# Two expert tiles summed by one-hot products, another bank for the last output projections, and the last gating moved

**Profile.** The page is one execution under the profiler, slowest core; times in us unless marked ns, Lnnn a source line. Parts: engine busy times, 40 slices in busy tenths (PEclk is TensorE's granted clock), DMA queues, the critical chain, the costliest instruction groups (busy, mean ns, idle before and its releaser), DMA issues.

```text
span 332.3 us, 9112 instructions
## 1 busy us (share of the span) xinstructions
PE 297.2 (89%) x3350; PEld 240.9 (72%) x3350; DVE 193.5 (58%) x596; ACT 135.4 (41%) x308; POOL 138.9 (42%) x160
## 2 busy tenths in 40 slices
PE   8999999988969999999969999979868999999920
PEld 3884566776459999999658877754437999999920
DVE  7972644483843444443544998775766565555516
ACT  4132222443637666667143345340023454454400
POOL 4771100050283444322232556764044666665320
PEclk9999999999999999999998999995999999999975
DMA  6845997011269766610300000000028867767127
GB/s 190 135 112 186 415 406 270 0 48 49 67 208 263 247 193 193 192 40 27 108 2 0 10 18 15 14 26 12 12 73 245 252 197 181 212 188 199 61 72 248
DMA packets 23639, 44.75 MB, mean 135 GB/s; under 512 B 4996, under 2 KB 14376, under 8 KB 23608
## 3 DMA queue, kind: packets, MB, share of 16 engines
q1 hardware_dynamic: 16472, 34.22, 32.6%
q0 software_dynamic: 4208, 7.82, 8.7%
q10 hardware_dynamic: 2928, 2.29, 2.2%
HBM read 37.53 MB, written 6.79 MB: 133 GB/s over the span
## 4 chain that ended last, share of the span: by engine, by line
PE 74%; DVE 11%; DMA 8%; issue 3%; ACT 1%; SPq 1%; DVEq 0%; POOL 0%; ACTq 0%; POOLq 0%
PE ps L689 70%; PE ps L692 4%; DMA xg<-xn_rows,gid 2%; DMA w_space<-in_w1a 2%; DMA w2a<-in_low 2%; DMA w2a<-y_rows 1%; DVE ohr L1750 1%; DMA w_space<-in_w1b 1%; DVE w_space L1495 1%; DVE w2a L1489 1%; DMA y_rows<-ys,did 1%; DVE stats L1646 1%; DVE w2b L1482 1%; DVE region L1592 0%; DVE H L1642 0%
## 5 line engine op out<-in xcount | busy, mean ns | idle before, releaser
L689 PE MATMUL ps<-xgT,w_space 64*128 64x128 f32 x1092 | 69.9, 275 | 2.7 <-DMA w_space<-in_w1a 1.6
L689 PEld LDWEIGHTS ps<-xgT,w_space 64*128 64x128 f32 x1092 | 65.5, 188 | 6.2 <-issue 3.7
L689 PE MATMUL ps<-w_space,hT 64*128 64x192 f32 x728 | 67.8, 328 | 0.1
L689 PEld LDWEIGHTS ps<-w_space,hT 64*128 64x128 f32 x728 | 59.1, 188 | 0.5 <-ACT hT L1337 0.2
L621 POOL DMA_INDIRECT y_rows<-ys,did x37 | 36.4, 984 | 55.0 <-DVE ys L1848 54.7
L612 POOL DMA_INDIRECT xg<-xn_rows,gid x38 | 36.9, 972 | 39.8 <-DVE did L1777 25.5
L689 PE MATMUL ps<-ones 128*128 128x512 bf16 x154 | 41.5, 414 | 1.2 <-DVE ones L1466 1.2
L588 POOL TENSOR_TENSOR rstd<-var_eps,mhalf 128x1 f32<-128x1 f32 (+1 forms) x28 | 16.7, 597 | 52.0 <-DVE var_eps L1580 52.0
L1831 DVE COPY xgT<-ps 128x256 f32<-128x256 f32 x38 | 16.1, 424 | 29.8 <-PE ps L692 27.7
L1350 ACT ACTIVATE w_space<-w2b 128x768 f32 x23 | 19.4, 843 | 28.0 <-PE ps L689 18.1
L689 PEld LDWEIGHTS ps<-ones 128*128 128x128 bf16 x154 | 15.6, 107 | 19.6 <-issue 7.2
(11 more groups left out here) (227 smaller groups left out, 463.6 us busy)
## 6 DMA issues: line engine op xcount, KB each, us to landing
w_space<-in_w1b SPq DMA_DIRECT2D x23, 384.0 KB
w_space<-in_w1a SPq DMA_DIRECT2D x15, 576.0 KB, 4.2
w2a<-in_w2a SPq DMA_DIRECT2D x8, 576.0 KB, 7.6
w2b<-in_w2b SPq DMA_DIRECT2D x8, 384.0 KB, 12.8
xn_rows<-xn SPq DMA_DIRECT2D x16, 96.0 KB, 1.6
region<-bn_rows ACTq DMA_DIRECT2D x2, 384.0 KB, 4.7
b2a<-in_b2a SPq DMA_DIRECT2D x1, 768.0 KB, 13.8
y_rows<-ys SPq DMA_DIRECT2D x1, 768.0 KB, 11.2
```

The lines of the kernel that those rows point to most:

```text
L689: return nc.tensor.matmul(o, l, r, start=start, stop=stop)
```

**Timings so far.**

- measured, median of 3: 333.49 us (333.12 to 334.05)
- profiled execution, its own time: 334.31 us
- its span: 332.3 us
- PE busy: 297.2 us, 89%
- DVE busy: 193.5 us, 58%
- ACT busy: 135.4 us, 41%
- POOL busy: 138.9 us, 42%
- mean granted TensorE clock: 0.967
- layer 1 attention, from the last expert tile to the routing: about 160 to 236 us of the span

**Computes.**

```python
def reference(x, ...):
    h = tokens(x)                                  # (4, 256, 192): 1024 rows, 8 tiles of 128
    h = h + spiking_attention(layernorm(h))
    # layer 0 experts: top 1 of 8, gelu, one row of output for each token
    logits = xt @ Ws + bs; probs = softmax(logits)
    routes = argmax(probs); prob_max = max(probs)
    y = gelu(xt @ W1[e] + b1[e]) @ W2[e] + b2[e]    # e = routes, F = 768
    h = h + y * prob_max[:, None]
    # layer 1 attention, 12 heads of 16, on (2, 512, 192)
    q, k, v = silu(x @ Wq), silu(x @ Wk), silu(x @ Wv)
    energy = (q @ k.T) * decay                     # causal, exp(log_slope * distance)
    out = energy @ v
    out = out * sigmoid(x @ Wg1 @ Wg2)
    h = h + layernorm(out @ Wo, ln_w, ln_b)
    # layer 1 experts: top 2 of 8, silu, F = 512
    h = h + combined(layernorm(h))
```

**Modification.** The last two expert tiles (13 and 14) instead of the last one alone go by one-hot products, accumulated in PSUM: sixteen products, two of which run before tile 14 is ready and four behind the first transpose, whose filler of six goes. Tile 13 is no longer stored, and the loads from `y_rows` wait for one store less. Rows from memory are added ahead of those from the products. The two one-hot matrices are built between expert tiles 0 to 2; the first lies in the space of `ohr`. The output projections of tiles 5 to 7 go to the transposes' bank 0 (`XT_BANK`), so that the values of tiles 6 and 7 wait for the statistics of tile 4 at most. VectorE gates the last tile ahead of the sum and statistics of tile 6 (`next_stats`). A filler in the first routing has 21 matmuls, not 17.

```diff
-        ohr = sb("ohr", [P, 2 * T, P], BF16)
+        ohr_all = sb("ohr", [P, T * P])
+        ohr = ohr_all[:, :].bitcast(BF16).rearrange("p (i n) -> p i n", n=P)
...
-        place_of = qm.rearrange("p u a e n -> p (u a e) n")
+        place_of = [ohr_all[:, :].rearrange("p (t n) -> p t n", t=T), qm.rearrange("p u a e n -> p (u a e) n")]
...
+        def out_bank(t):
+            return OUT_BANK if t < T - 3 else XT_BANK
...
+        def left_psum(t):
+            return bank((QK_BANK, SC_BANK + 2, SC_BANK, SC_BANK, SC_BANK + 1, SC_BANK + 1, SC_BANK + 3, SC_BANK + 3)[t], P, D, t % 2 * 2 * P)
...
-                sp.wait_ge(m["put1"], 16 * (n // 2))
+                sp.wait_ge(m["put1"], 16 * (n // 2 - 1 + k))
...
-                for s in range(n + AHEAD - 1 + k):
+                for s in range(n + AHEAD - 2 + 2 * k):
...
-                    filler(17, 7)
+                    filler(21, 7)
...
-            pe.wait_ge(ffn[0]["y"], NT0)
-            for t in range(T):
-                last = mm(left(t), place_of[:, t, :], ys[:, (NT0 - 1) % 2, :])
-                if t % 2 == 1:
-                    last.then_inc(left_done, 1)
+            def left(t, i):
+                if t == 0:
+                    pe.wait_ge(ffn[0]["y"], NT0 - 1 + i)
+                return mm(left_psum(t), place_of[i][:, t, :], ys[:, (NT0 - 2 + i) % 2, :],
+                          i == 0, i == 1)
+            def left_pair(t):
+                for u in (t, t + 1):
+                    left(u, 0)
+                    last = left(u, 1)
+                last.then_inc(left_done, 1)
...
             def values(t):
                 u = t % 2
                 pe.wait_ge(v_ready, t + 1)
                 if t >= 1:
-                    pe.wait_ge(attn_out, t)
+                    pe.wait_ge(attn_out, min(t, T - 3))
                 if t >= HALF:
+                    pe.wait_ge(og_ready, t)
...
             def out_projected(t):
                 pe.wait_ge(og_ready, t + 1)
-                mm(bank(OUT_BANK, P, XW, 2 * P), og[:, t % 2, 0:P], wo[:, 0, :], True, False)
-                mm(bank(OUT_BANK, P, XW, 2 * P), og[:, t % 2, P:2 * P], wo[:, 1, :], False, True).then_inc(wo_done, 1)
-
+                if t >= T - 3:
+                    pe.wait_ge(batch_copied, T)
+                    pe.wait_ge(attn_out, t)
+                mm(bank(out_bank(t), P, XW, 2 * P), og[:, t % 2, 0:P], wo[:, 0, :], True, False)
+                mm(bank(out_bank(t), P, XW, 2 * P), og[:, t % 2, P:2 * P], wo[:, 1, :], False, True).then_inc(wo_done, 1)
+            left(0, 0)
+            left(1, 0)
+            left(0, 1)
+            left(1, 1).then_inc(left_done, 1)
+            left_pair(2)
+            left_pair(4)
             router_output()
-            filler(6, XT_BANK)
             transposed(0)
+            left_pair(6)
             pe.wait_ge(wg_ready, 1)
             project(0)
...
                 for s in range(1, XB):
                     xt(s + 1, (s + 1) % 2, True)
                     y(s - 1, (s - 1) % 2, (s - 1) // 2, s > 2)
+                    if k == 0 and s <= 2:
+                        v.tensor_tensor(place_of[s - 1], spread(cst[:, C_IOTA:C_IOTA + P], 1, [P, T, P]),
+                                        spread(sm[:, 4 + s, :], 2, [P, T, P]), ALU.is_equal)
...
-            for t in range(3):
-                input_left(t)
-            input_sum(0)
-            input_sum(1)
+            from_memory(0)
+            from_memory(1)
+            settle()
+            for t in range(2):
+                did_(from_left(t))
+                input_stats(t)
             normalise(2, 0, 1)
-            input_sum(2)
+            from_memory(2)
+            settle()
+            did_(from_left(2))
+            input_stats(2)
             for t in range(3, T):
-                input_left(t)
+                last = from_left(t)
+            last.then_inc(left_ready, 1)
+            dve.wait_ge(left_ready, 1)
...
                 if t + 3 < T:
-                    input_sum(t + 3)
+                    from_memory(t + 3)
+                    input_stats(t + 3)
+                if t == T - 1:
+                    gated(t)
                 if t >= 1:
                     next_stats(t - 1)
                 if t + 1 < HALF:
                     keys_decayed(t + 1)
-                gated(t)
+                if t < T - 1:
+                    gated(t)
```

More of the change, by code:

```diff
@@ L1058, in _ @@
             last.then_inc(router_sum, 1)
-            def left(t):
-                return bank(4 + t // 2, P, D, t % 2 * 2 * P)
-            pe.wait_ge(ffn[0]["y"], NT0)
-            for t in range(T):
-                last = mm(left(t), place_of[:, t, :], ys[:, (NT0 - 1) % 2, :])
-                if t % 2 == 1:
-                    last.then_inc(left_done, 1)
+            def left(t, i):
[8 more added lines that the diff above has]
+                last.then_inc(left_done, 1)
             def router_output():
@@ L1129, in scores @@
                 if t == 0:
-                    pe.wait_ge(left_ready, T)
+                    pe.wait_ge(left_ready, 1)
                 if t >= 1:
@@ L1369, in outputs_in @@
                 act.wait_ge(ffn[k]["put0"], 16 * ((n + k) // 2))
-                act.wait_ge(ffn[k]["put1"], 16 * (n // 2))
+                act.wait_ge(ffn[k]["put1"], 16 * (n // 2 - 1 + k))
             softmax_exp(0)
@@ L1858, in mlp @@
                                            -1.0 / D, router[D2:P, :, 0, :], ALU.mult, ALU.add).then_inc(router_ready, 1)
-                    did_(v.scalar_tensor_tensor(sm[:, 5, :], cst[:, C_TOK:C_TOK + T], -float(P),
-                                                did[0][:, n - 1:n].to_broadcast([P, T]), ALU.mult, ALU.add))
+                    did_(v.scalar_tensor_tensor(sm[:, 5:7, :], spread(cst[:, C_TOK:C_TOK + T], 1, [P, 2, T]), -float(P),
+                                                spread(did[0][:, n - 2:n], 2, [P, 2, T]), ALU.mult, ALU.add))
                     settle()
-                    v.tensor_tensor(place_of, spread(cst[:, C_IOTA:C_IOTA + P], 1, [P, T, P]),
-                                    spread(sm[:, 5, :], 2, [P, T, P]), ALU.is_equal)
                 for s in range(1, XB):
@@ L1891, in _, with from_memory, from_left, input_stats @@
             mlp(0)
[L1895 to L1903, removed]
+            def from_memory(t):
                 dve.wait_ge(back[0][t], 16)
                 did_(v.scalar_tensor_tensor(H[:, t, :], xn[:, t, :], pmax[:, 0, t:t + 1], H[:, t, :], ALU.mult, ALU.add))
+            def from_left(t):
+                dve.wait_ge(left_done, t // 2 + 1)
+                return v.scalar_tensor_tensor(H[:, t, :], left_psum(t), pmax[:, 0, t:t + 1], H[:, t, :],
+                                              ALU.mult, ALU.add)
+            def input_stats(t):
                 settle()
@@ L1959, in out_stats @@
                 dve.wait_ge(wo_done, t + 1)
-                norm_stats(3, bank(OUT_BANK, P, D, 2 * P), t)
+                norm_stats(3, bank(out_bank(t), P, D, 2 * P), t)
                 norm_var(3, t)
-                v.scalar_tensor_tensor(ao[:, t % 2, :], bank(OUT_BANK, P, XW, 2 * P), mv[:, 3, t, 0:1], lnw[:, 0, :],
+                v.scalar_tensor_tensor(ao[:, t % 2, :], bank(out_bank(t), P, XW, 2 * P), mv[:, 3, t, 0:1], lnw[:, 0, :],
                                        ALU.subtract, ALU.mult).then_inc(attn_out, 1)
```

**Outcome.** The edit saved 0.77% of the run time.

The changed kernel takes 330.91 us (median of 20 runs, 329.59 to 334.16), the kernel before in the same sessions 333.74 us (median of 20). The ratio is 0.9923, 95% interval 0.9899 to 0.9947: a gain of 0.8%, about 2.6 us. The profiled execution took 330.43 us over a span of 328.6 us, where the one before took 334.31 us over 332.3 us. The mean granted clock rose from 0.967 to 0.977.

A forecast was written before the change was run, and what follows sets the result against it. TensorE was taken to set the pace in layer 1's attention stage. The terms 0.5 - 1.4 - 2.1 = -3.0 us gave 330.5 us, or 331.9 if the clock loss stays; predicted 330.7 us, range 329.4 to 332.3.

The forecast's parts named there:

- the clock in the second tile's projection: Early attention stage, layer 1: moved products fill a TensorE idle stretch, likelier than not removing a loss of 1.4 us.
- The tail: End of layer 1's attention stage: last statistics 1.4 us earlier and fillers no longer ending late, 2.1 us gained in all.
- the last projection about 1 us: End of the attention stage: with another bank, gating ends near 224.7 us and the last output projection near 225.7 us.
- The lateness: End of the attention stage: 28 fillers end at 236.1 us, one-hots are there at 235.1; starting over 2 us earlier removes this.
- The head: Start of layer 1's attention stage: products behind the first transpose add 0.3 us, one-hot builds 0.2 us; 0.5 us lost.
- ScalarE's loads would follow its two weight copies: Start of the attention stage: these loads need about 2 us after the copies, so first normalised rows come about when before.
- The builds: Between expert tiles, ahead of the attention stage: two one-hot builds cost 0.2 us.

**Why the prediction was right in its sum and wrong in two of its three terms.**

The prediction was 330.7 us, a gain of 2.8 us, within 329.4 to 332.3 us. Measured were 330.91 us and a ratio of 0.9923 (0.9899 to 0.9947), a gain of 2.6 us. The sum held, partly by luck. It had three terms: plus 0.5 us at the start of the attention stage, minus 1.4 us for the clock in the second tile's projection, minus 2.1 us at the end of the stage. The last came near what the traces show. The second is not in the timed runs, and the first had the wrong sign.

**The main cause of the gain is the end of the attention stage.** With nothing but the last three output projections in the transposes' bank and the last gating ahead of the sum, the kernel took 331.26 us, ratio 0.9912 (0.9884 to 0.9940): all of the gain. With the one-hot products and the earlier loads alone it took 333.85 us, ratio 1.0006 (0.9974 to 1.0039): none that can be measured. In the kernel before, TensorE could not compute the last tile's values until VectorE had read the output projection of the tile before out of the same PSUM bank, and it idled for 1.78 us; the projection after that ran at half the clock, 1.67 us instead of 0.92 us, and the 28 fillers behind it took 8.04 us instead of 6.21 us. With the other bank and the gating moved, TensorE holds its full clock there in three traces of three, and the ranks of the second routing start 12.7 us behind the output projection of tile 6 instead of 15.1 us. How much of this is the wait and how much the clock, no run separates. The Trainium skill, "Perfetto Trace Analysis", section Matmuls, says that independent matmul groups should rotate through different PSUM banks so that the evacuation of one overlaps the next group's matmuls. The trace agrees: the last values' matmuls start at 219.33 us and again at 220.21 us, while VectorE reads the projection before them from 220.07 to 221.17 us.

**The tail was sized nearly right.** The forecast was 2.1 us: 1.4 us because the last statistics come earlier, limited by GpSimd, which is still normalising tile 6, and 0.7 us because the fillers no longer run past the moment at which the one-hots are ready. The traces of before and after give 2.44 us (15.13 less 12.69). Counted from the output projection of tile 6, the one-hots end at 14.33 us before and 12.64 us after, which is 1.69 us; the ranks then started 0.80 us late before and 0.05 us late after, which is 0.75 us. GpSimd did set the last root, at 225.23 us, right behind its own work on tile 6. Three more traces of kernels with the old bank show how far one trace carries: the tail took 15.14 us with only the gating moved, 15.04 us with only the products and the loads changed, and 14.00 us with four fillers added, so that against 12.7 us the gain is 1.3 to 2.4 us; and in the last two the fillers took 7.31 and 7.00 us and the ranks were not late at all (0.06 and 0.05 us). The lateness, too, belongs to some runs and not to the program. The forecast gave the last projection about 1 us, which supposes the full clock, but it did not say why the clock should hold there; that it does was seen only in the traces.

**The bank carries the gain; what the gating adds is not shown by the timings.** The gating moved alone gave 334.24 us, ratio 1.0012 (0.9982 to 1.0042), with the 1.78 us wait still there. With the gating put back into the changed kernel, so that the bank, the products and the loads stay changed, it took 331.81 us, ratio 0.9942 (0.9903 to 0.9982), which the interval of the whole change (0.9899 to 0.9947) overlaps. In the one trace of that form TensorE idled 1.84 us while VectorE summed tile 6 first, the last projection ran at half the clock again, and the ranks started 14.9 us behind tile 6's output projection, not 12.7. I had expected the gating to make no difference, since GpSimd seemed to be the limit either way. In this trace it was not: the root waited 1.34 us for VectorE. But the traced run was one of the longer ones (333.34 us, mean clock 0.961 where the median of the ten is 0.974), and five of the ten lie at 330.7 to 331.2 us, where most runs of the whole change lie. How often the clock falls in that form is open.

**The failed step is the clock in the second tile's projection.** The prediction said that its 3.11 us, against 1.69 us later, came from TensorE's idle stretches ahead of it, that the moved products would fill one of them, and that this would give back 1.4 us, more likely than not. (The stretches were 1.13, 0.78 and 0.79 us long; from 170 to 173.5 us TensorE was in fact busy for 2.29 us.) In the trace after, the projection does take 1.69 us. But with only the bank and the gating changed, a program that is unchanged up to 200 us, it took 1.69 us too, and with only the gating moved, equally unchanged, 1.68 us. So the fall in the trace of before was a matter of the run and not of the program. The timed runs show no such gain either: the products and loads alone give 0.9 us at most (ratio 1.0006, 0.9974 to 1.0039) where 2.1 us were expected, and four fillers put into the idle stretch of the kernel before gave 334.65 us, ratio 1.0016 (0.9986 to 1.0045), 0.5 us at most. One trace showed a stretch at half clock, and I priced it as if every run had it. How many runs of the kernel before have the fall is open: the traced runs with the gating moved and with the fillers were each the shortest of their ten. The Trainium skill, "TensorE: Matmul & The Clock Gate", section What's actually happening, says that the same kernel can show different numbers of slow matmuls at its start from run to run. The traces here show the same in the middle of a kernel: of three of the same program up to that point, one has the fall.

Whether an idle stretch there makes a fall more likely is also open. With the four products moved back ahead of the first transpose in the changed kernel, so that TensorE idles 1.13 us again, it took 333.61 us, ratio 0.9967 (0.9930 to 1.0003), and in its one trace the clock fell in the first projection (2.98 us).

**The head was mis-sized the other way.** I expected plus 0.5 us: the first projection 0.3 us later and 0.2 us for the one-hot builds. The first projection came 0.67 us earlier (6.38 us behind the summed last expert tile instead of 7.05; 6.37 us with the products and loads alone). The step that failed is that ScalarE's loads would follow its two weight copies: its queue issued the first two at 159.60 us, with the first copy still running, so that the first normalised rows came 1.0 us earlier (164.24 us instead of 165.24), not at the old time. The builds cost 0.15 us: from the third expert tile's first stage to the last tile's sum there are 57.58 us instead of 57.43. The head is thus worth about 0.5 us by the traces, too little for the timing to tell from nothing.

**One term was put at nothing.** From the start of the ranks to the end of the span, where the second expert layer runs, there are 97.4 us after and 96.4 us before. The three other traces with the new bank have 97.2 to 97.5 us, the two others with neither bank nor products 96.3 and 96.5 us, and the products and loads alone 98.3 us. So about 1 us is lost behind the attention stage. Which wait costs it is not shown.

So an error of 1.4 us in favour of the change and one of about 1 us against it nearly cancelled. By the terms of the two traces, 0.5 us and 2.4 us gained and 1.0 us lost, the gain would be 1.9 us; the interval of the timing, 1.8 to 3.4 us on 333.74 us, holds it, and holds the 2.9 us without the loss too. The traced spans differ by more, 3.7 us, because the trace of before has the chance fall of the clock and that of after has not.

**What to carry to other kernels.**

When the engine that sets the pace waits for another engine to read a PSUM bank at the end of a pipeline, give the last stages a bank that has already come free. Here that made the gain. Ordering the reader's work so that what the pacing engine needs next comes first gave nothing alone (1.0012), and whether it adds to the bank the timings can't tell (0.9923 with it, 0.9942 without, with overlapping intervals). In the traces a wait of a bit under 2 us cost more than itself, since the clock fell behind it.

Before a slow stretch in one trace is put into a sum, look whether it belongs to the program: a second trace of the same code could have taken 1.4 us out of this prediction. The mean clock of a run does not tell it: the trace with the fall in the second projection has 0.967, and that of the gating alone, without this fall, 0.962, as its clock fell elsewhere.

Fillers that keep TensorE busy have a length in time that depends on the clock (6.2 us, or 7.0 to 8.6 us for the same 28), so at half clock they can end behind the work they wait for and turn into a delay of their own: 0.8 to 1.3 us in three of the five traces in which they ran slow.

**What was not expected of the hardware.**

The granted clock is not a property of the program in a stretch with idle times of 0.8 to 1.1 us. In the first attention tiles it fell in the second projection in one trace (3.11 us for 25 matmuls) and in the first in another (2.98 us), and in neither in six more. From 80 to 82 us, where the programs of before and of the gating alone are the same, it was 1.00 in one trace and 0.55 in the other. Behind the idle stretches of 1.78 and 1.84 us near the end it fell in all five traces that have one.

A fall cost nothing where only fillers run: in the trace after, the clock is 0.63 from 232 to 236 us, among the fillers between the ranks and the slot maps, and the first routed tile is gathered 9.07 us behind the start of the ranks, against 9.05 us before, where the clock was 1.00 there.
